# The prologue of an eight-core attention and feed-forward layer: new order of its steps, another route for the copied columns, and a root by Ln and Exp

## The diff under test

Steps of the prologue stand in another order: the four experts now follow the turning of the own tiles, with the qk products behind them. GpSimd waits at its start until VectorE has scaled its own tiles. The expert weights are loaded ahead of the first projection weights. The first reciprocal root is made by ScalarE with Ln and Exp and one correction by VectorE. The own columns are copied by GpSimd (three) and ScalarE (one) and not by DMA. Of the identity matmuls at the start 26 are left of 44, and short groups of them (HOLD) are released by links of VectorE's chain. The order of the later steps of the prologue differs too; of both lists the first part is shown.

```diff
--- before.py
+++ after.py
@@ -1,5 +1,6 @@
 from contextlib import ExitStack
 
+import math
 import numpy as np
 
 import concourse.bass as bass
@@ -38,7 +39,9 @@
 TAIL = NT - 2
 GROUP = 32
 GROUPS = P // GROUP
-WARM_UP = 44
+LN_SCALE = 2.0 ** -44
+WARM_UP = 26
+HOLD = ((2, 4), (4, 4), (5, 4), (6, 2), (7, 1))
 POOL_LO = tuple(range(TAIL))
 SLOTS = QT * (QT + 1) // 2
 
@@ -62,26 +65,27 @@
 
 
 PROLOGUE = [
-    ("split", 0, 0, "pool"), ("norm", 0, 0, None), ("scale", 0, 0, "dve"), ("split", 4, 0, "pool"), ("scale", 0, 2, "dve"),
-    ("scale", 0, 1, "act"), ("scale", 0, 3, "dve"), ("xturn", 0, 0, 4), ("xturn", 0, 1, 1), ("xturn", 0, 2, 3), ("xturn", 0, 3, 5),
-    ("split", 5, 0, "pool"), ("norm", 0, 1, None), ("warm", 0, 0, 2), ("expert", 0, 0, 1), ("split", 2, 0, "pool"), ("qk", 0, 2, 5),
-    ("qk", 0, 0, 3), ("warm", 0, 1, 0), ("warm", 0, 2, 1), ("scale", 0, 7, "act"), ("scale", 0, 4, "act"), ("split", 5, 1, "pool"),
-    ("scale", 0, 5, "dve"), ("scale", 0, 6, "dve"), ("expert", 0, 1, 6), ("expert", 0, 2, 7), ("expert", 0, 3, 5), ("xturn", 0, 4, 4),
-    ("xturn", 0, 5, 1), ("warm", 0, 3, 1), ("up", 0, 0, 7), ("split", 5, 2, "dve"), ("split", 5, 3, "dve"), ("qk", 0, 1, 4),
...
+    ("norm", 0, 0, None), ("split", 4, 0, "pool"), ("scale", 0, 0, "dve"), ("split", 0, 0, "pool"), ("scale", 0, 1, "act"),
+    ("scale", 0, 2, "dve"), ("scale", 0, 3, "dve"), ("xturn", 0, 0, 3), ("xturn", 0, 1, 5), ("xturn", 0, 2, 1), ("xturn", 0, 3, 4),
+    ("own", 0, 3, "pool"), ("warm", 0, 0, 0), ("warm", 0, 1, 2), ("norm", 0, 1, None), ("warm", 0, 2, 0), ("expert", 0, 0, 3),
+    ("own", 0, 0, "pool"), ("scale", 0, 4, "dve"), ("split", 5, 0, "pool"), ("warm", 0, 3, 0), ("scale", 0, 5, "act"), ("expert", 0, 1, 4),
+    ("expert", 0, 2, 1), ("scale", 0, 7, "dve"), ("scale", 0, 6, "act"), ("own", 0, 1, "pool"), ("split", 5, 1, "pool"),
+    ("expert", 0, 3, 7), ("qk", 0, 2, 6), ("qk", 0, 0, 5), ("xturn", 0, 4, 4), ("xturn", 0, 5, 1), ("split", 5, 2, "pool"),
+    ("own", 0, 2, "act"), ("split", 2, 0, "dve"), ("split", 5, 3, "dve"), ("up", 0, 0, 3), ("up", 0, 1, 7), ("qk", 0, 1, 1),
+    ("hid", 0, 0, None), ("hid", 0, 1, None), ("up", 0, 2, 5), ("up", 0, 3, 7), ("hid", 0, 2, None), ("hid", 0, 3, None), ("up", 1, 0, 6),
+    ("split", 1, 0, "pool"), ("v", 0, 0, 4), ("v", 0, 1, 5), ("split", 6, 0, "pool"), ("scores", 0, 0, None), ("exp", 0, 0, None),
...
 ]
 
 
@@ -199,6 +203,7 @@
         stats = sb("stats", [P, NT, 6])
         moments = sb("moments", [P, NT, 2])
         rstd, shifted, halved, tmp, tmp2 = (sb(n, [P, NT]) for n in ("rstd", "shifted_variance", "negated_half_of_it", "tmp", "tmp2"))
+        root_bias = sb("biases_of_log_and_exp", [P, 2])
         guess, offset = sb("guess", [P, NT]), sb("negated_mean_by_rstd", [P, NT])
         top8, top2 = sb("top8", [P, QT, 8]), sb("top2", [P, QT])
         neg_max, prob_sum, prob_rcp = (sb(n, [P, 4 * QT]) for n in ("neg_max", "prob_sum", "prob_rcp"))
@@ -219,10 +224,12 @@
         s_wlo = [sem(f"weights_split{i}") for i in range(4)]
         s_pool, s_dve = sem("pool_chain"), sem("vector_chain")
         s_const = sem("constants_made")
+        s_bias, s_root = sem("root_biases_made"), sem("first_root_by_act")
         s_moments, s_rstd, s_offset = sem("moments_made"), sem("rstd_made"), sem("offset_made")
         s_eghi, s_eglo, s_uphi, s_uplo, s_dnhi, s_dnlo = (sem(n) for n in ("eg_hi", "eg_split", "up_hi", "up_split", "down_hi", "down_split"))
         s_uplo_pool = sem("up_split_by_pool")
-        s_xn, s_xn_act, s_xt, s_xthi, s_xtlo, s_xq = (sem(n) for n in ("xn_made", "xn_made_by_act", "x_turned", "xT_hi_made", "xT_lo_made", "own_moved"))
+        s_xn, s_xn_act, s_xt, s_xthi, s_xtlo, s_xq = (sem(n) for n in ("xn_made", "xn_made_by_act", "x_turned", "xT_hi_made", "xT_lo_made", "own_copied_by_act"))
+        s_xq_pool = sem("own_copied_by_pool")
         s_ex, s_exread = sem("expert_done"), sem("expert_read")
         s_up, s_relu, s_sq, s_hhi, s_hlo = (sem(n) for n in ("up_done", "relu_made", "square_made", "hid_hi_made", "hid_lo_made"))
         s_dn, s_y, s_yn, s_fin, s_beta = (sem(n) for n in ("down_done", "y_made", "y_scaled", "ffn_added", "beta_added"))
@@ -337,6 +344,18 @@
 
             return 3 * n + ((2, 3, 1)[i] if n == 0 else i + 1)
 
+        def own_copy(i):
+
+            dst, src = ((xT_hi, xq_hi), (xT_lo, xq_lo))[i // KT]
+            own = dst[:, i % KT, :].rearrange("p (u o j) -> p u o j", o=2, j=BLOCK)[:, :, 0, :]
+            return own, src[:, i % KT, :].rearrange("p (u j) -> p u j", j=BLOCK).bitcast(F32)
+
+        def wait_own(engine):
+            by_act = sum(step[0] == "own" and step[3] == "act" for step in STEPS)
+            for made, count in ((s_xq, by_act), (s_xq_pool, 2 * KT - by_act)):
+                if count:
+                    engine.wait_ge(made, count)
+
         def out_piece(n, i):
 
             if n < HEADS - 1:
@@ -372,6 +391,22 @@
             link(engine.tensor_tensor(t, r, halved[:, ts], ALU.mult))
             link(engine.tensor_tensor(t, t, r, ALU.mult))
             return times_sum(r, t, 1.5 ** 2, r)
+
+        def own_log():
+            return tmp[:, 0:QT], guess[:, 0:QT]
+
+        def own_deviations(dve, link):
+            ts = slice(0, QT)
+            h, t, s, made = (bank(SMALL_BANK, n * NT, QT) for n in range(4))
+            g = own_log()[1]
+            link(dve.tensor_scalar(h, moments[:, ts, 1], EPS, -0.5, ALU.add, ALU.mult))
+            dve.wait_ge(s_root, 2)
+            link(dve.tensor_tensor(t, h, g, ALU.mult))
+            link(dve.tensor_tensor(s, t, g, ALU.mult))
+            dve.scalar_tensor_tensor(out=made, in0=s, scalar=1.5, in1=g, op0=ALU.add, op1=ALU.mult)
+            dve.scalar_tensor_tensor(out=rstd[:, ts], in0=s, scalar=1.5, in1=g, op0=ALU.add, op1=ALU.mult).then_inc(s_rstd, 1)
+            dve.wait_ge(s_rstd, 1)
+            dve.scalar_tensor_tensor(out=offset[:, ts], in0=made, scalar=-1.0, in1=moments[:, ts, 0], op0=ALU.mult, op1=ALU.mult).then_inc(s_offset, 1)
 
         def deviations_by_dve(dve, link, half):
 
@@ -399,8 +434,8 @@
         def _(sp):
             for a in range(2):
                 sp.dma_start(acc[:, 2 * a:2 * a + 2, :], x_own[:, 2 * a:2 * a + 2, :]).then_inc(s_own[a], 16)
+            sp.dma_start(eg_raw, eg_w).then_inc(s_eg, 16)
             sp.dma_start(raw[0], w[0, 0]).then_inc(s_first[0], 16)
-            sp.dma_start(eg_raw, eg_w).then_inc(s_eg, 16)
             for a in range(2):
                 rest = x[BLOCK:P].rearrange("p (t a) d -> p a t d", a=2)[:, a]
                 sp.dma_start(others[a * BLOCK:(a + 1) * BLOCK], rest).then_inc(s_others, 16)
@@ -409,12 +444,6 @@
             sp.dma_start(up_half(prob[:, 0:KT * INTER], 1), up_half(up_w, 1)).then_inc(s_upraw[1], 16)
 
             sp.dma_start(mask[:, S - 2 * P:S], causal).then_inc(s_mask, 16)
-            sp.wait_ge(s_upraw[1], 16)
-            sp.wait_ge(s_xtlo, QT)
-            for dst, src in ((xT_hi, xq_hi), (xT_lo, xq_lo)):
-                for k in range(KT):
-                    own = dst[:, k, :].rearrange("p (u o j) -> p u o j", o=2, j=BLOCK)[:, :, 0, :]
-                    sp.dma_start(own.bitcast(F32), src[:, k, :].rearrange("p (u j) -> p u j", j=BLOCK).bitcast(F32)).then_inc(s_xq, 16)
             sp.wait_ge(s_xt, QT + 2)
             sp.dma_start(down_raw, down_w).then_inc(s_downraw, 16)
             sp.dma_start(raw[1], w[0, 1]).then_inc(s_first[1], 16)
@@ -428,7 +457,7 @@
                     sp.wait_ge(s_ex, QT)
                     sp.wait_ge(s_up, 8)
                     sp.wait_ge(s_qk, 3)
-                    sp.wait_ge(s_xq, 16 * 2 * KT)
+                    wait_own(sp)
                 elif n == 1:
                     sp.wait_ge(s_dn, QT)
                 else:
@@ -475,6 +504,7 @@
             eg_flat = [t[:, :, :].rearrange("p k n -> p (k n)") for t in (eg_hi, eg_lo)]
             down_flat = [t[:, :, :].rearrange("p i n -> p (i n)") for t in (down_hi, down_lo)]
 
+            pool.wait_ge(s_xn, sum(step[0] == "scale" and step[2] < QT and step[3] == "dve" for step in STEPS))
             for kind, n, i, where in STEPS:
                 if kind == "split":
 
@@ -494,6 +524,9 @@
                     elif n == DOWN:
                         pool.wait_ge(s_dnhi, 1)
                         low(down_flat[1], down_raw, down_flat[0]).then_inc(s_dnlo, 1)
+                elif kind == "own" and where == "pool":
+                    pool.wait_ge(s_xtlo, QT)
+                    pool.tensor_copy(*own_copy(i)).then_inc(s_xq_pool, 1)
                 elif kind == "hid":
                     j, cols = 4 * n + i, slice(i * 512, (i + 1) * 512)
                     pool.wait_ge(s_hhi, j + 1)
@@ -541,10 +574,13 @@
 
             for _ in range(WARM_UP):
                 pe.transpose(bank(0, 0, P), ident[:, :], ident[:, :])
+            for links, turnings in HOLD:
+
+                pe.wait_ge(s_dve, links)
+                for _ in range(turnings):
```

(40 more changed lines are left out.)

## The program it belongs to

```python
xn = layernorm(x)                        # x: 4 x 1024 x 256, eps 1e-5
q, k, v = (xn @ W for W in (Wq, Wk, Wv)) # 16 heads of 128
attn = softmax(causal(q @ k.T * 128**-0.5)) @ v @ Wo
shared = square(relu(xn @ up_w)) @ down_w
moe = (xn @ expert_w) * top_k(xn @ gate_w, 2).sum(-1)
y = shared + moe
out = x + attn + (y - mean(y)) * rsqrt(var(y) + 1e-5) * gamma + beta
```

## The kernel as it stood

| what | before |
|---|---|
| median time (lowest to highest of 3 runs) | 298.62 us (298.18 to 298.69) |
| profiled execution: its time | 298.76 us |
| profiled execution: span of the slowest core (core 7) | 297.0 us |
| spans of the eight cores | 293.7 to 297.0 us |
| TensorE busy | 287.7 us, 97% |
| VectorE, ScalarE, GpSimd busy | 223.2, 186.4, 166.8 us |
| share of TensorE in the chain that ended last | 93% |

### Profiler output for the unedited kernel

The page is one execution under the profiler, slowest core; times in us unless marked ns, Lnnn a source line. Parts: engine busy times, 40 slices in busy tenths (PEclk is TensorE's granted clock), DMA queues, the critical chain, the costliest instruction groups (busy, mean ns, idle before and its releaser), DMA issues.

```text
span 297.0 us, 5476 instructions; the slowest of 8 cores (293.7 to 297.0 us)
## 1 busy us (share of the span) xinstructions
PE 287.7 (97%) x1816; PEld 261.4 (88%) x1816; DVE 223.2 (75%) x491; ACT 186.4 (63%) x387; POOL 166.8 (56%) x182
## 2 busy tenths in 40 slices
PE   7599999999999999999999999999999999999995
PEld 7489999898989899898989898989898989898994
DVE  2986559658789779777977787868786868586784
ACT  1536755556666767575757585858475857676752
POOL 1542599338387868366845766395638571747010
PEclk9779999999999999999999999999999999999999
DMA  5976602442654455435443635164525251515101
GB/s 150 290 180 176 76 0 72 110 105 58 178 151 113 112 137 139 111 99 150 125 126 81 167 102 148 46 175 110 158 56 155 61 155 35 130 40 154 47 2 72
DMA packets 28732, 33.80 MB, mean 114 GB/s; under 512 B 8736, under 2 KB 25248, under 8 KB 28576
## 3 DMA queue, kind: packets, MB, share of 16 engines
q1 hardware_dynamic: 26464, 26.11, 33.8%
q0 software_dynamic: 2240, 7.34, 10.2%
HBM read 12.20 MB, written 0.52 MB: 43 GB/s over the span
## 4 chain that ended last, share of the span: by engine, by line
PE 93%; DVE 2%; DMA 2%; issue 1%; POOL 0%; ACT 0%; DVEq 0%; SPq 0%
PE ps L534 89%; PE ps L676 2%; DMA acc_y<-x_own 2%; DVE acc_y L841 1%; PE ps L642 1%; PE ps L557 1%; POOL up_or_pT L468 0%; ACT up_or_pT L698 0%; DVE acc_y L951 0%; DVE stats L819 0%; PE ps L549 0%; DVEq L152 0%; DVE up_or_pT L936 0%; DVE moments L825 0%; SPq L401 0%
## 5 line engine op out<-in xcount | busy, mean ns | idle before, releaser
L468 POOL TENSOR_TENSOR w_lo<-w_raw_or_others,w_hi 128x512 fp32r<-128x512 f32 x32 | 41.4, 1295 | 37.4 <-ACT w_hi L698 37.3
L468 POOL TENSOR_TENSOR up_or_pT<-xq_eg_or_moved,up_or_pT 128x512 fp32r<-128x512 f32 (+2 forms) x42 | 41.9, 1020 | 35.1 <-ACT up_or_pT L698 35.0
L774 ACT ACTIVATE prob_or_up_raw<-ps,neg_max 128x256 f32<-128x256 f32 (+1 forms) x64 | 50.6, 791 | 11.0 <-DVE neg_max L908 10.9
L908 DVE CUSTOM_DVE_ANT_0 ps<-ps,mask 128x256 f32<-128x256 f32 (+1 forms) x64 | 52.2, 835 | 5.5 <-PE ps L534 4.6
L468 POOL TENSOR_TENSOR up_or_pT<-down_or_moved,up_or_pT 128x512 fp32r<-128x512 f32 (+2 forms) x42 | 42.1, 1016 | 17.9 <-ACT up_or_pT L698 17.8
L698 ACT ACTIVATE qk_hi<-ps 128x512 fp32r<-128x512 f32 x48 | 28.5, 597 | 33.8 <-PE ps L534 32.5
L863 DVE TENSOR_TENSOR qk_lo<-ps,qk_hi 128x512 fp32r<-128x512 f32 x32 | 22.0, 689 | 25.3 <-ACT qk_hi L698 25.3
L534 PE MATMUL ps<-w_lo,xT_hi 128*128 128x256 f32 x128 | 37.4, 292 | 0.0
L534 PE MATMUL ps<-xT_lo,w_hi 128*128 128x512 f32 x92 | 36.3, 395 | 0.1
L534 PE MATMUL ps<-xT_hi,w_hi 128*128 128x512 f32 x92 | 36.4, 395 | 0.0
L534 PE MATMUL ps<-w_hi,xT_lo 128*128 128x256 f32 x128 | 36.3, 284 | 0.0
(11 more groups left out here) (124 smaller groups left out, 649.8 us busy)
## 6 DMA issues: line engine op xcount, KB each, us to landing
xq_eg_or_moved<-blocks_or_down_raw SPq DMA_DIRECT2D x128, 80.0 KB, 2.3
down_or_moved<-blocks_or_relu SPq DMA_DIRECT2D x112, 80.0 KB, 2.1
w_raw_or_others<-w POOLq DMA_DIRECT2D x28, 256.0 KB, 3.6
w_raw_or_others<-w SPq DMA_DIRECT2D x4, 256.0 KB, 8.2
prob_or_up_raw<-up_w SPq DMA_DIRECT2D x2, 512.0 KB, 8.7
blocks_or_down_raw<-down_w SPq DMA_DIRECT2D x1, 1024.0 KB, 7.4
acc_y<-x_own SPq DMA_DIRECT2D x2, 256.0 KB, 3.9
w_raw_or_others<-x SPq DMA_DIRECT2D x2, 256.0 KB, 7.6
```

Of the source, the lines that this page charges most:

```text
L468: return pool.tensor_tensor(dst, raw, high.bitcast(F32), ALU.subtract)
L774: act.activation(prob_at(i), sc_cols(i), ACT.Exp, bias=neg_max[:, at:at + 1], scale=-1.0, accum_out=prob_sum[:, at:at + 1]).then_inc(s_exp, 1)
L908: dve.tensor_tensor_reduce(out=sc_cols(i), in0=sc_cols(i), in1=mask[:, S - 2 * P * (i + 1):S], scale=1.0, scalar=MASKED, op0=ALU.add, op1= ...
```

## On the chip

Run time went down by 1.0%.

The kernel after takes 295.32 us (median of 6 runs) and the kernel before 298.34 us beside it (6 runs). The ratio is 0.9895, with a 95% interval of 0.9877 to 0.9913. By the two medians 3.0 us are gone, by the ratio 3.1 us. The profiled execution took 296.12 us; the span of its slowest core, now core 3, is 294.3 us.

The account below looks back on a forecast made before the run. TensorE was taken to bound the kernel. Core 4, at 296.0 us, would gain 2 to 2.5 us, making the slowest span about 293.7; with 1.7 us between span and time, 295.4 us, 293.2 to 298.3 in 8 of 10 cases.

Parts of the forecast that it names:

- a little from fewer gaps: Prologue, core 4: small gain beside the earlier start, the two together 2 to 2.5 us.
- an earlier start passes on to the end: First 24 us: the change is worth what it takes off there on the core ending last; start term 1.9 us.
- the first expert would start 1.9 us earlier: First expert product: from 13.41 to about 11.5 us, through shorter scalings and root, against a later expert-weight low part.
- The lock between VectorE and GpSimd: Three VectorE scalings, 3.02 us: last seemingly held up by GpSimd's low part; GpSimd's wait should remove about 1.8 us.
- the short identity runs would keep the clock up, for 2.4 us on the slowest core: Core 7, before 13 to about 18.3 us: filled idle stretches let 4.9 us of TensorE work take half as long.
- the other cores hardly lost their clock: Cores other than 7: little clock loss, so core 4 at 296.0 us gains only 2 to 2.5 us.
- The slowest core: Slowest span after the change: about 293.7 us, from core 4 at 296.0 us.
- The danger that GpSimd would be late with its low parts: GpSimd's up and hidden low parts: three more copies delay them, TensorE loses its clock, 4 to 5 us back, 300 us.

## Review

### Why the prediction was right, and which steps of it failed

The time was forecast at 295.4 us and measured at 295.32. The sum came out, but partly by luck: two of its steps did not hold as they were put, and what they lacked came from a term that was hardly counted.

- **The main cause of the measured 3.0 us** is the order of the first steps behind the turning of the own tiles. With the new root, the early load of the expert weights, GpSimd's wait and the new order of the first seven steps alone, the kernel took 297.13 us against 298.26: 1.1 us. With the new order up to the first qk product of the other tiles added (with its banks, its engines for the scaling of the other tiles, and two identity runs fewer), it took 295.57 against 298.06: 2.5 us. What the order does is seen on TensorE. With the preparation alone it waited 0.8 to 0.9 us for the scaling of the other tiles on the four cores that kept full clock, and 0.2 to 0.5 us for a qk low part on three of them, because VectorE made two qk low parts first (16.08 to 17.35 us on core 0) and scaled after them. In the new order the four experts keep TensorE busy in that time and these waits are gone. The prediction had this only as "a little from fewer gaps" on top of 1.9 us for the earlier start, 0.1 to 0.6 us by its own sum; that term was mis-sized, since the order gives about 1.4 us in time (2.5 less 1.1).
- **That an earlier start passes on to the end is the step that failed.** With the preparation alone the first expert product came 1.0 us earlier in the median of the eight cores, the first up product behind it only 0.5 us, and the mean span of the cores that kept their clock fell by 0.3 us (294.7 to 294.4). TensorE ran into the same wait of 0.8 us for the other tiles. The new order was worth 1.8 us more on such cores, about what had been put down to the start.
- **The order counts as a whole.** With the experts first but in the old banks the kernel took 297.16 us, with the new banks 296.78 us, both 0.5% under the kernel before like the preparation alone. In the old banks the 0.8 us wait for the scaling went and another of up to 0.8 us came, for VectorE's read of the fourth expert; in the new banks that went and the wait for the low part of the other tiles' columns grew from 0.4 us to 1.2 to 1.4 us. Only the run that also put the second up product into that last gap gained, 1.2 us over the one before it.
- **That the first expert would start 1.9 us earlier**, at 11.5 us, was partly right. On the slowest core it moved from 13.41 to 11.98 us, 1.4 us, and in the median of the eight cores from 12.44 to 11.24. The root fell by 0.53 us (estimated 0.6), and the three scalings from 3.02 to 1.05 us. But that stretch was long on three cores of eight before, and what sets the start afterwards is not the scalings or the low part of the expert weights alone. It is also ScalarE, which on the slowest core waits until 9.96 us for projection weights before it scales tile 1. With GpSimd's wait for the scalings taken out again the time was 295.55 us, the same within its interval.
- **The lock between VectorE and GpSimd** is a real mechanism. Three scalings take 1.05 us alone and 2.01 to 3.02 us when a subtraction of GpSimd runs beside them. The Trainium skill, "SBUF — State Buffer", section "SBUF: two separate sides", calls the port pair that the two share an exclusive lock, held for the whole instruction. The traces agree: without GpSimd's wait, two of the three scalings on core 0, the third of which took 0.40 us, lasted 1.30 and 1.36 us, beside subtractions of 1.32 and 1.42 us.
- **That the short identity runs would keep the clock up, for 2.4 us on the slowest core, failed.** In the profiled execution after, three cores of eight still fell to half clock, core 3 behind an idle stretch of 2.26 us. There the half clock lasted about 3.4 us instead of the 6.8 us of core 7 before, so 1.7 us of full clock were lost instead of 3.4. With one long row of 44 identity runs and no short ones the kernel took 295.55 us. The term was also too large for the old order: between the first expert and the first up product core 7 at half clock needed 9.02 us and four cores at full clock 8.6, waits for VectorE of 1.0 to 1.1 us included. By that, an estimate, a full clock there would have been worth 0.4 us and not 2.4.
- **What did change is how many cores fell, and how long.** Counting cores with a mean granted clock under 0.996, the mean was 4.4 to 4.9 of 8 before, 3.2 with the preparation alone, 1.4 after (5 runs) and 0.5 with the long row (4 runs). The prediction took it from one execution that the other cores hardly lost their clock; over the runs more than half of them did. Falls that bring a core below 0.990, as the 6.8 us of core 7 do, came on 30 of 240 cores before and on none in any other kernel here, the preparation alone included. That fewer and shorter idle stretches do this is argued from the traces, not shown by a run of its own.
- **The slowest core** was put at 293.7 us, in the belief that the cores that keep their clock gain 2 to 2.5 us. The size held: the mean span of such cores fell from 294.5 to 294.7 us to 292.4, 2.1 to 2.3 us, and the span of the slowest core, in the mean over the runs, from 296.3 to 296.9 us (30 runs on three occasions) to 293.4 (5 runs). It was the order that gave most of it, and not the start.
- **The danger that GpSimd would be late with its low parts** behind three copies of about 1 us, and push the time to 300 us, did not come about. The copies took 0.60 us each, and TensorE waits 0.2 us on most cores for a low part from GpSimd, before and after (0.6 to 0.7 us on two cores before).
- **The copies** by GpSimd and ScalarE instead of DMA stay open: 295.90 us with DMA against 295.32, with intervals that overlap. So does the order of the later steps: the run with the new first steps alone had all later ones in the old order and came as far as the whole change with copies by DMA (ratios 0.9918 and 0.9919).

One cost is new. On cores 1 and 6 of the kernel after TensorE waits 0.9 us for an exponential by ScalarE, at about 65 us on core 1:

```profile
PE ps L567 <- ACT prob_or_up_raw L822: 0.9, 1, 0.9
```

In front of it, until 61.61 us, ScalarE stood for 3.64 us until blocks moved by DMA had landed. No run isolates it.

### What to carry to other kernels

Where one engine is busy 97% of the span and the rest of its idle time lies in the first microseconds, list its waits in order of time, and for each step ask what the engine that feeds it does just before: most of the gain was there. An earlier start is worth only what the next wait lets through. Taking one wait away only brings the engine to the next one (here 0.8 us for a bank became 1.2 us for a low part), so judge an order only once the whole row of waits is filled with work. When a measured sum agrees with the forecast, still take the terms apart, since two of them can be off in opposite ways. And look at the clock of every core over several runs: one execution showed one fallen core where more than half fell on average.

### What the runs showed that was not expected

Idle stretches of nearly the same length did not have the same effect on the clock. Without GpSimd's wait, core 3 idled 2.4 us for the scaling of tile 1 and kept full clock; in the kernel after, core 3 idled 2.3 us and fell to half, and core 7 fell behind stretches of 0.46, 0.44 and 0.92 us. Where the clock fell in the kernel after it came back after about 3.4 us on each of the three cores.
